# k first and v last in two layers, q's bias moved to VectorE, fewer waits at the start, and new issue orders, in an eight-layer transformer stack

## The chip, the cores and the metric

The kernel runs on all 8 cores of one Trainium2 chip. There are 32 sequences; each core takes 4 of them and works alone, with every parameter on each core. The metric is the device time of the slowest core, in microseconds (us).

## What is computed

x has shape [32, 256, 128]. The reference adds eight layers to it, one after the other, each fed by a layer norm without weights (`ln`):

```python
x = x + attn_a(ln(x), w_q, w_k, w_v, w_o)     # a: 16 heads of 8, 4 kv heads; rms norm of q, k; rotary; tanh cap 50; causal
x = x + ffn0(ln(x), ...)                      # f1: x @ base.T + b, plus low-rank experts by top-2 router
x = x + attn_b(ln(x), ...)                    # b: own layer norm, rotary, full softmax attention, own residual
x = x + ffn0(ln(x), ...)                      # f2: as f1
x = x + deltanet(ln(x), Wq, Wk, Wv, Wb, ...)  # d, s, r: 8 heads of 16; k /= |k|; v = silu(x Wv); beta = sigmoid(x Wb);
                                              #    S += beta k (v - k S), o = q S, token by token; layer norm of o
x = x + ffn1(ln(x), ...)                      # g1: attention over the 16 heads of one token, then 8 gated experts
x = x + hawk(ln(x), ...)                      # h: gated linear recurrence, decay exp(-8 softplus(lambda) sigmoid(.))
x = x + ffn1(ln(x), ...)                      # g2: as g1
```

In ffn1, with `rms` as its norm: `q = rms(x) @ Wq + bq`, `kv = (rms(x) @ Wdown + bdown) @ Wup + bup`, and for each token `att = softmax(q k^T / sqrt(8))` over heads. All arithmetic is float32 apart from three-part bfloat16 splits of q and k for the scores of a and b.

## The kernel before

**Lanes and issue orders.** Each of a core's 4 sequences is a lane with its own buffers, its own semaphores and two of the 8 PSUM banks, `ps[:, 2*lane : 2*lane+2]`; `half(0..3)` are the four 256-column halves of these banks. A layer is a generator for each engine that yields between its steps. `run` walks the digits of `ORDER[eng]`: digit 2 issues the next step of lane 2 on that engine. So the five strings of `ORDER` fix, engine by engine, how the four lanes interleave. Each engine works strictly in that order, and a step that waits for a semaphore holds back everything behind it, of every lane. The number after `yield` is a due time for whoever writes the orders; the kernel doesn't use it.

**Start.** SP issues the loads in this order: tokens of lane 0, first constants, columns, tokens of lanes 1 to 3, first weights (a_q to a_o), the other constants, the bias rows (`consts_in` reaches 32 with these two), the other weights. GpSimd (POOL) fills rows 32 to 64 of the four KX with ones (`ones_made`), and then in `a_layer` clears parts of `bands` lane by lane, in the order 1, 3, 2, 0, before it does anything of a k. VectorE (DVE) clears the four VX, makes the eps columns, `ident_b`, the decay of the h layer (with three activations of ScalarE, ACT) and the masks. The block of TensorE (PE) waits for first constants, `made` and all four `ones_made` before its first matmul; ACT waits for `made` and `dec`.

**a layer.** After the norm: PE makes q and q2 (the rotated partner), then v into `half(2)`; DVE copies v into VX (`a_vx`), which frees `half(2)` for k and k2. ACT squares q and k, DVE turns k and then q by the rotary tables, PE takes the means of the squares (`a_ms`), ACT turns them into factors (`a_rms`), DVE scales k (`a_kf`) and q and splits q in three. k is split by ACT, POOL, ACT, POOL (`a_k_high`, `a_k_rest`, `a_k_middle`, `a_k_parts`). SP stores the parts in DRAM and loads them again in another layout (`a_kx`, `a_qx`), and with both in place the 16 score products, caps, exponentials, masks and value products of that lane run (`pe_attend`, `act_attend`). The cap is a tanh from another table set than Ln, so ACT loads a table whenever a step of another kind stands between those of a.

**b layer.** The same with 16 k heads; before the exponentials DVE takes the maximum of each score row (L763, 16 reductions a lane).

**d and s layers.** PE makes k, v, beta's logits and q; ACT copies q, squares k, and works out both sigmoids in six activations (`d_sigmoids`, L815 to L820); then PE sums the squares of k, DVE writes v twice (L832) and guards the norm, ACT makes its inverse root (L824, L825), DVE scales k. `s_layer` is the chunked delta rule: small products in the 32 x 32 corners of the array (`pairs`, L869), an inverse of 16 x 16 blocks on DVE (L909 to L923), round trips through DRAM for the gram matrix and the inverse, and a chain of 15 steps PE to DVE (L942).

**g layers.** After the norm PE makes the latent (L1083, `half(1)`) and, for each of two token tiles, q as tokens by channels into `half(0)`: first the bias, as a product of a row of ones with the row `g_bq` (L1086), then q itself on top (L1087). ACT adds the bias of the latent (L1145) and copies q out of PSUM into `qf` (L1146). PE makes k and v into `half(2)` and `half(3)` (L1093), DVE multiplies q with k for all pairs of heads (L1065, 128x2048), sums (L1188, L1190), and later the same with v (L1071, L1206).

## Time and profile before

| | |
|---|---|
| median of 3 runs | 632.38 us (631.35 to 634.72) |
| the profiled execution | 632.14 us |
| its span, slowest core (core 2) | 630.4 us |
| spans of the 8 cores | 623.3 to 630.4 us, granted clock 0.810 to 0.831 |
| busy: PE, DVE, ACT, POOL | 482.7, 383.0, 333.5, 120.7 us |
| weight loads of PE (beside its matmuls) | 317.5 us |
| table loads of ACT | 15, 19.2 us |

The page of the profile gives a span in 40 equal slices with the busy tenths of each engine; the windows view does the same for stretches of one's own choosing; the chain of waits follows the work that ended last back to the start; the lines view groups instructions by source line with their mean duration. L numbers are lines of the kernel before. A PE that is busy isn't a PE at its peak, since matmuls overlap.

### The profile page before, as it was taken

To read this page: it belongs to the slowest core of one execution; us is meant where nothing else is said; L and a number is where in the kernel's file an instruction comes from. 1 tells how busy PE (TensorE), PEld (TensorE's weight loads), DVE (VectorE), ACT (ScalarE), POOL (GpSimd) and SP (SyncE) were. 2 spreads that over 40 slices of the span, in tenths; PEclk is the share of its full clock that TensorE was granted. 3 is DMA by queue.
4 is the path that set the end of the run, shared out by engine and by line. 5 is a ranking of instruction groups with operands and counts; after the bars stand their busy time and mean duration, and the time that the engine had idled before them with its cause. 6 is when DMAs were issued, how large, how long until landed. Compare 5 with 4: busy or idle time off the path is not lost.

```text
span 630.4 us, 15131 instructions; the slowest of 8 cores (623.3 to 630.4 us)
## 1 busy us (share of the span) xinstructions
PE 482.7 (77%) x6552; PEld 317.5 (50%) x6552; DVE 383.0 (61%) x854; ACT 333.5 (53%) x698; POOL 120.7 (19%) x96
## 2 busy tenths in 40 slices
PE   4746878786677888886776856888989978738797
PEld 3413345454243433555554655656667656425576
DVE  5660001285975742665563855499997499799950
ACT  3557998641234667563232001232689998714466
POOL 9924673310023554410000000000000000000000
PEclk9955888997778998987565565777999997759999
DMA  7355000017044000111202100000000000000001
GB/s 181 136 136 115 1 3 1 2 33 168 2 103 100 3 3 2 19 20 20 29 21 30 21 4 4 3 1 1 2 0 1 1 1 1 1 0 1 1 1 33
DMA packets 33870, 18.96 MB, mean 30 GB/s; under 512 B 19148, under 2 KB 32652, under 8 KB 32972
## 3 DMA queue, kind: packets, MB, share of 16 engines
q1 hardware_dynamic: 33804, 18.00, 12.7%
q8 instruction: 51, 0.84, 0.6%
q14 instruction: 15, 0.12, 0.1%
HBM read 11.18 MB, written 6.72 MB: 28 GB/s over the span
## 4 chain that ended last, share of the span: by engine, by line
PE 38%; DVE 28%; ACT 15%; DMA 9%; issue 7%; POOL 2%; SPq 1%; DVEq 0%; ACTq 0%; POOLq 0%
PE ps L869 6%; PE ps L476 4%; DVE bands L1071 4%; DVE bands L1065 4%; PE ps L449 3%; DMA bands<-q_out 3%; PE ps L338 3%; PE ps L1122 3%; PE ps L341 2%; DVE arena L763 2%; PE ps L1138 2%; PE ps L1102 2%; ACT arena L501 2%; ACT arena L499 2%; ACT arena L492 2%
## 5 line engine op out<-in xcount | busy, mean ns | idle before, releaser
L449 PE MATMUL ps<-bands 128*128 128x256 bf16 (+1 forms) x256 | 49.3, 297 | 29.5 <-ACT arena L492 10.0
L501 ACT ACTIVATE arena<-ps,eps 128x512 f32<-128x512 f32 x64 | 42.1, 684 | 33.5 <-PE ps L449 33.4
L1166 ACT ACTIVATE bands<-ps,eps,small 128x128 f32<-128x128 f32 x128 | 47.9, 455 | 12.3 <-PE ps L1122 10.9
L763 DVE TENSOR_REDUCE arena<-ps 128x2 f32<-128x512 f32 x64 | 41.5, 686 | 15.8 <-PE ps L716 15.2
L785 POOL TENSOR_TENSOR arena<-arena 128x512 f32<-128x512 f32 x32 | 41.1, 1301 | 48.9 <-PE ps L476 38.9
L449 PEld LDWEIGHTS ps<-bands 128*128 128x128 bf16 x256 | 19.4, 106 | 60.2 <-issue 19.0
L869 PE MATMUL ps<-arena,bands 32*32 32x16 f32 (+1 forms) x1984 | 35.4, 212 | 15.7 <-DVE arena L942 8.1
L618 POOL TENSOR_TENSOR arena<-arena,const_sb 128x512 f32<-128x512 f32 x32 | 39.8, 1273 | 39.4 <-ACT arena L499 39.4
L869 PEld LDWEIGHTS ps<-arena,bands 32*32 32x32 f32 x1984 | 30.0, 135 | 26.9 <-issue 15.5
L1102 PEld LDWEIGHTS ps<-const_sb,bands 128*128 128x128 f32 x256 | 35.9, 214 | 8.6 <-DVE bands L1206 5.8
L1122 PE MATMUL ps<-w_sb,arena 128*128 128x512 f32 x64 | 35.3, 637 | 5.9 <-ACT bands L1166 4.9
L1065 DVE TENSOR_TENSOR bands<-arena,ps 128x2048 f32<-128x2048 f32 x16 | 35.8, 2282 | 6.4 <-PE ps L1093 6.4
L1102 PE MATMUL ps<-const_sb,bands 128*128 128x128 f32 x256 | 37.3, 300 | 3.1 <-DVE bands L1206 3.0
L514 DVE TENSOR_TENSOR arena<-ps,arena 128x256 f32<-128x256 f32 x8 | 3.3, 422 | 58.6 <-ACT arena L509 58.6
L476 PE MATMUL ps<-arena,VX 128*32 128x256 f32 (+1 forms) x512 | 35.8, 395 | 3.9 <-POOL arena L618 3.6
L338 PE MATMUL ps<-x,const_sb 128*128 128x256 f32 x64 | 25.4, 494 | 16.3 <-DVE x L1322 8.0
L716 PE MATMUL ps<-bands 128*128 128x256 bf16 x128 | 27.8, 326 | 12.4 <-DVE arena L763 6.8
L341 PE MATMUL ps<-arena,const_sb 128*128 128x256 f32 x88 | 32.5, 459 | 6.0 <-ACT arena L347 2.7
L1071 DVE TENSOR_TENSOR bands<-VX,ps 128x2048 f32<-128x2048 f32 x16 | 36.5, 2279 | 0.1
L869 PE MATMUL ps<-bands 32*32 32x32 f32 (+1 forms) x1504 | 29.8, 244 | 7.1 <-issue 6.7
L492 ACT ACTIVATE arena<-ps 128x384 f32<-128x384 f32 x64 | 28.7, 492 | 12.1 <-PE ps L449 11.8
L869 PEld LDWEIGHTS ps<-bands 32*32 32x32 f32 x1504 | 26.2, 141 | 11.6 <-issue 11.4
(271 smaller groups left out, 1036.5 us busy)
## 6 DMA issues: line engine op xcount, KB each, us to landing
bands<-q_out SPq DMA_DIRECT2D x8, 384.0 KB, 5.3
w_sb<-weights_dram SPq DMA_DIRECT2D x1, 2284.0 KB, 17.5
q_out<-arena SPq DMA_DIRECT2D x8, 192.0 KB, 2.6
bands<-k_out SPq DMA_DIRECT2D x4, 384.0 KB, 5.7
const_sb<-consts_dram SPq DMA_DIRECT2D x1, 1360.0 KB, 9.4
q_out<-arena SPq DMA_DIRECT2D x8, 128.0 KB, 2.6
k_out<-arena SPq DMA_DIRECT2D x4, 192.0 KB, 2.5
x<-x_dram_in SPq DMA_DIRECT2D x4, 128.0 KB, 4.2
```

The lines of the kernel that those rows point to most:

```text
L338: pe.matmul(half(2), K("center"), src, start=True, stop=True).then_inc(sem(ph + "centered"), 1)
L341: pe.matmul(half(3), K("mean"), sq, start=True, stop=True).then_inc(sem(ph + "variance"), 1)
L449: ins = pe.matmul(ps[:, BANK, t * SEQ:(t + 1) * SEQ - lo], KX[:, hk, t * P:(t + 1) * P], QX[:, h, lo:SEQ], start=True, stop=True)
L476: ins = pe.matmul(ps[STRIP * g:STRIP * (g + 1), BANK + 1, (where - 2) * SEQ + lo:(where - 1) * SEQ], lhs, rhs, start=(i == 0 and t == 0 an ...
L501: act.activation(PR[:, n % RING, 0:width], scores, ACT.Exp, scale=scale, bias=ZERO)\
L763: e.tensor_reduce(neg_max[:, :, n], ps[:, BANK + n % 2, :].rearrange("p (t k) -> p t k", t=TT), AX_X, ALU.max, negate=True).then_inc(sem(" ...
L869: ins = pe.matmul(out[two], lhs[two], rhs[two], skip_group_check=True, **flags)
L1065: return eng_.tensor_tensor(products[t].rearrange("p (h g d) -> p h g d", h=HEADS, g=HEADS), q_tok[:, t].unsqueeze(2).broadcast_to([P, HEA ...
L1071: return eng_.tensor_tensor(products[t].rearrange("p (g h d) -> p g h d", g=HEADS, h=HEADS), scores[:, t].rearrange("p h g -> p g h").unsq ...
L1102: ins = e.matmul(half(1)[:, t * P:(t + 1) * P], products[t][:, n * P:(n + 1) * P], K("ident"), start=(t == 0 and n == 0), stop=(n == sums ...
L1122: e.matmul(ps[:, BANK + 1, :], xn[:, t * P:(t + 1) * P], W("g_e", quad * 4 * P, (quad + 1) * 4 * P), start=True, stop=True)\
L1166: ins = e.activation(gated[:, r, n, :], ps[:, BANK + 1, n * P:(n + 1) * P], ACT.Identity, bias=ZERO, scale=small[:, 3, expert:expert + 1])
```

## The change

1. **a layer.** PE makes k and k2 first (into `half(2)` and `half(3)`), then q and q2; v comes after `a_rms`, into `half(2)`. ACT squares k before q. The mean of k's squares waits for `a_k_turned`, that of q's for `a_q_squared`. ACT signals k's factor as `a_rms_k` and q's as `a_rms`, and DVE scales k on the first. The copy of v into VX comes after the split of q. Scores wait for `ones_made` as well.
2. **Start.** PE's block waits for the first constants alone, ACT's for nothing. DVE makes the eps columns first, then clears VX, then waits for the first constants. `ident_b`, half of the decay and the masks are made in the DVE step behind lane 0's copy of v; ACT's part of the decay comes behind lane 0's f1 exponential, and DVE ends it in lane 0's d layer.
3. **d and s layers.** PE makes k, then q and beta, and v behind `s_even`. ACT squares k as soon as k is there; beta's Ln and Exp lie between those of the norm; the three activations of v come in the s layer behind `s_odd`, and DVE's two writes of v and the transposition of KV behind `s_reads`.
4. **g layers.** The bias matmuls and the row of ones are gone. q goes to `half(3)` behind `x1`; the latent has its own signal and no longer waits for q; DVE adds `g_bq` while it takes q out of PSUM (`q_kept`), in place of ACT's copy; k and v wait for `q_kept`, as they overwrite `half(3)`. DVE makes xn before x1, and ACT the factor for xn first.
5. **Orders.** All five strings of `ORDER` are new. DVE issues 861 instructions instead of 854, ACT 694 instead of 698, PE 16 fewer products.

```diff
@@ a_layer, PE
+                    e.matmul(half(2, 32), W("a_k"), xn, start=True, stop=True)
+                    e.matmul(half(3, 32), W("a_k2"), xn, start=True, stop=True).then_inc(sem("a_k"), 1)
+                    yield 7
                     e.matmul(half(0), W("a_q"), xn, start=True, stop=True)
                     e.matmul(half(1), W("a_q2"), xn, start=True, stop=True).then_inc(sem("a_q"), 1)
-                    yield 7
+                    yield 11
+                    e.wait_ge(*after("a_k_turned"))
+                    e.wait_ge(consts_in, 32)
+                    e.matmul(half(3, 32), K("kv_mean", 32), tb[0:32, :], start=True, stop=True)
+                    yield 12
+                    e.wait_ge(*after("a_q_squared"))
+                    e.matmul(half(2), K("head_mean"), sq, start=True, stop=True).then_inc(sem("a_ms"), 1)
+                    yield 14
+                    e.wait_ge(*after("a_rms"))
                     for t in range(TT):
                         ins = e.matmul(half(2)[:, t * 32:(t + 1) * 32], xn[:, t * P:(t + 1) * P], W("a_v"), start=True, stop=True)
...
@@ g_layer, PE
-                    if L == "g1_":
-                        e.wait_ge(row_made, 2)
-                        e.wait_ge(*after("g_ones"))
-                    e.matmul(half(1, LATENT), W("g_down"), xn, start=True, stop=True)
+                    e.matmul(half(1, LATENT), W("g_down"), xn, start=True, stop=True).then_inc(sem(L + "latent"), 1)
                     yield 10
+                    e.wait_ge(*after(L + "x1"))
                     for t in range(TT):
-                        e.matmul(half(0)[:, t * P:(t + 1) * P], ones_row[:, :], R("g_bq")[0:1, :], start=(t == 0), stop=False, skip_group_check=True)
-                        ins = e.matmul(half(0)[:, t * P:(t + 1) * P], xn[:, t * P:(t + 1) * P], W("g_q"), start=False, stop=True, skip_group_check=True)
+                        ins = e.matmul(half(3)[:, t * P:(t + 1) * P], xn[:, t * P:(t + 1) * P], W("g_q"), start=True, stop=True)
                     ins.then_inc(sem(L + "qd"), 1)
                     yield 12
-                    e.wait_ge(*after(L + "x1"))
...
                     e.wait_ge(*after(L + "down"))
+                    e.wait_ge(*after(L + "q_kept"))
@@ g_layer, ACT
-                    e.activation(latent[0:LATENT, :], half(1, LATENT), ACT.Identity, bias=C("g_bdown", rows_=LATENT))
-                    e.activation(qf, half(0), ACT.Copy).then_inc(sem(L + "down"), 1)
+                    e.activation(latent[0:LATENT, :], half(1, LATENT), ACT.Identity, bias=C("g_bdown", rows_=LATENT)).then_inc(sem(L + "down"), 1)
@@ g_layer, DVE
+                    yield 11
+                    e.wait_ge(*after(L + "qd"))
+                    e.tensor_tensor(qf.rearrange("p (t c) -> p t c", t=TT), half(3).rearrange("p (t c) -> p t c", t=TT),
+                                    R("g_bq").unsqueeze(1).broadcast_to([P, TT, P]), ALU.add).then_inc(sem(L + "q_kept"), 1)
@@ s_layer, DVE (the same step gone from d_layer, and the transposition from the top of s_layer)
+                    yield 4
+                    e.wait_ge(*after("d_sigmoids"))
+                    for i in range(2):
+                        ins = e.scalar_tensor_tensor(KV_t[:, :, 2 + i, :], half(1).rearrange("p (c t) -> p c t", c=CHUNKS), odd_even[:, i:i + 1],
...
@@ block.tensor, block.scalar
             pe.wait_ge(first_consts_in, 16)
-            pe.wait_ge(made, 4 + LANES)
-            pe.wait_ge(ones_made, LANES)
             run(pe, "pe")
...
-            act.wait_ge(columns_in, 16)
-            act.wait_ge(first_consts_in, 16)
-            act.wait_ge(made, 4 + LANES)
...
-            act.wait_ge(dec, 3)
             run(act, "act")
```

## Rows read from the trace of the kernel before

**Rows 1.** Windows view, core 2: start and end us, length, then the columns named.
```profile
core 2: us, PE busy (x) PEld busy (x) DVE busy (x) ACT busy (x) POOL busy (x), PEclk, DMA share, GB/s
42.00:127.00 85.00, 63.20 (x678) 34.08 (x682) 10.07 (x43) 69.36 (x114) 40.42 (x33) 0.78 0.14 30
155.00:175.00 20.00, 14.02 (x57) 5.91 (x56) 18.89 (x39) 3.81 (x9) 1.34 (x2) 0.67 0.05 12
280.00:400.00 120.00, 85.31 (x3440) 66.38 (x3430) 65.05 (x188) 27.19 (x63) 0.00 (x0) 0.59 0.11 17
400.00:603.00 203.00, 164.69 (x1173) 119.36 (x1174) 177.14 (x244) 126.06 (x277) 0.00 (x0) 0.87 0.00 1
```
**Rows 2.** Timeline, start to 32 us: start, length, engine, line, count [idle before, releaser].
```profile
0.75 7.12 POOL L1404 MEMSET bands<- 32x2048 f32 x4 [0.29 <-POOLq L1557]
...
5.54 0.57 DVE L1421 CAST ident_b<-const_sb 128x128 bf16<-128x128 f32 x1 [0.33 <-DMA const_sb<-consts_dram]
...
8.12 1.09 PE L522 MATMUL ps<-const_sb,x 128*128 128x128 f32 x4 [8.12 <-POOL bands L1404]
...
25.95 3.51 POOL L608 MEMSET bands<- 64x4096 f32 x1
...
29.55 0.81 POOL L401 TENSOR_TENSOR arena<-arena 32x256 f32<-32x256 f32 x1
30.88 1.01 POOL L404 TENSOR_TENSOR arena<-arena 32x256 bf16<-32x256 f32 x1 [0.53 <-ACT arena L396]
```
**Rows 3.** The chain of waits, 42 to 60 us: start, length, what.
```profile
42.05 3.85 DMA bands<-q_out
...
55.60 2.69 issue
```
**Rows 4.** Lines view by form: busy us, mean ns of one, idle before.
```profile
L236 ACT ACT_TABLE_LOAD x15 | 19.2, 1283 | 2.5 <-PE ps L449 1.5 <-PEq L1557 0.8
L763 DVE TENSOR_REDUCE arena<-ps 128x2 f32<-128x512 f32 x64 | 41.5, 686 | 15.8 <-PE ps L716 15.2
L376 DVE TENSOR_TENSOR arena<-ps,arena 128x256 f32<-128x256 f32 x20 | 8.3, 421 | 34.3 <-ACT arena L355 34.2
L1086 PE MATMUL ps<-row_sb,ones_row 1*128 1x128 f32 x32 | 9.6, 387 | 0.0
L1146 ACT ACTIVATE arena<-ps 128x256 f32<-128x256 f32 x8 | 2.9, 364 | 0.0
```
**Rows 5.** Timeline of ACT around one table load.
```profile
90.61 0.47 ACT L492 ACTIVATE arena<-ps 128x384 f32<-128x384 f32 x1
91.10 1.28 ACT L236 ACT_TABLE_LOAD   x1
92.40 0.84 ACT L508 ACTIVATE arena<-ps,eps 128x256 f32<-128x256 f32 x2
```
**Rows 6.** The chain of waits, 130 to 240 us, its shares by line.
```profile
by line: DMA bands<-q_out 15.4%; DVE arena L763 13.0%; PE ps L716 7.4%; ACT arena L501 6.9%; PE ps L476 6.4%; PE ps L449 5.5%; issue 4.9%; DMA bands<-arena 4.9%; DMA q_out<-arena 4.8%; DMA k_out<-arena 3.4%; SPq L412 2.0%; SPq L417 1.6%; PO
```
**Rows 7.** The chain of waits in the d layer of the last lane.
```profile
318.67 0.88 DVE bands L832 x2
...
319.96 0.44 DVE arena L840
...
320.42 0.52 ACT arena L824
...
320.96 0.52 ACT arena L825
```
**Rows 8.** The chain of waits in the g layers, 350 to 538 us.
```profile
350.12 0.72 PE ps L1086 x2
350.85 0.72 PE ps L1087 x2
351.57 0.72 PE ps L1086 x2
...
402.58 0.41 PE ps L1086 x2
403.00 0.42 PE ps L1087 x2
...
405.17 1.10 PE ps L1093 x4
```
**Rows 9.** The view of waits: who waited for whom, us in all, times, longest.
```profile
DVE bands L1065 <- PE ps L1093: 6.4, 5, 4.7
```

More of the change, by code:

```diff
@@ L807, in d_layer @@
+                    e.matmul(half(1), W("d_v"), xn, start=True, stop=True).then_inc(sem("d_v"), 1)
                 if eng == "act":
                     yield from act_norm(e, 0, "d_", e=EPS5)
+                    yield 6.5
+                    e.wait_ge(*after("d_k"))
+                    e.activation(sq, half(0), ACT.Square).then_inc(sem("d_k_squared"), 1)
                     yield 7
-                    e.wait_ge(*after("d_kvbq"))
+                    e.wait_ge(*after("d_qb"))
                     e.activation(KQ[:, :, 1, :], half(2).rearrange("p (c t) -> p c t", c=CHUNKS), ACT.Copy)
-                    e.activation(sq, half(0), ACT.Square)
@@ L1009, in s_layer @@
                     e.activation(KV_t[:, :, 1, :], KQ[:, :, 0, :], ACT.Identity, bias=ZERO, scale=odd_even[:, 1:2]).then_inc(sem("s_odd"), 1)
+                    yield 1
+                    e.wait_ge(*after("d_v"))
+                    use_table(e, LN_EXP_SET)
+                    yield from link(e, "act", e.activation(ta, half(1), ACT.Exp, scale=-1.0, bias=ZERO))
+                    yield from link(e, "act", e.activation(ta, ta, ACT.Ln, bias=ONE))
+                    e.activation(tb, ta, ACT.Exp, scale=-1.0, bias=ZERO).then_inc(sem("d_sigmoids"), 1)
                     yield 2
```

247 lines of the change are left out of this document (123 added, 124 removed).

## The prediction, made before the changed kernel ran

> **What bounds the kernel now.** I read the windows view first, for each engine's share stage by stage. No engine is the bound throughout [rows 1]. From 42 to 127 us the a attention runs: ACT is busy for 69.4 of 85 us and DVE for 10.1. From 155 to 175 us it is the other way round: DVE, which takes the row maxima of b, is busy for 18.9 of 20 us and ACT for 3.8. From 280 to 400 us the delta layers run: nobody is above 71%, the granted clock of PE is 0.59, near the lower of its two levels, and the time is latency. From 400 to 603 us the g and h layers run: DVE is busy for 177.1 of 203 us and PE for 164.7, ACT for 126.1. Then I read the timeline of the start, for what the first matmul waits for; the chain of waits, for which pieces of each stage lie on the path; and the lines view, for the price of one instruction. The reader is to see two things: the four lanes go through a and b nearly in step, so that stages bound by different engines don't overlap, and the last third is shared between DVE and PE.
>
> **The sum** starts from the profiled execution, 632.14 us, which is 0.24 us below the median of the three runs. Its span is 630.4 us and 1.7 us lie around it. I leave those alone.
>
> **1. The start: 0 (from -2.6 to 0).** The first matmul comes at 8.12 us because four memsets of POOL end at 7.87, while the first constants are there at 5.54 [rows 2]. So lane 0 can begin up to 8.12 - 5.54 = 2.6 us earlier. But POOL does its clearing in the same lane order in both orders, lane 0 last, and ends it at 25.95 + 3.51 = 29.46 us; the first thing it does of a k is the rest of lane 0 at 29.55 [rows 2]. None of these memsets waits for PE. So lane 0's parts of k, its stores and loads, and its first scores stay where they are. SP now puts lane 0's load of k ahead of lane 1's stores and its load of q behind them, which moves nothing by more than some tenths. The masks that leave the start cost DVE about 2.4 us after lane 0's copy of v, in a stretch where DVE will be full but POOL, not DVE, holds lane 0.
>
> **2. The other lanes of a: -2.7 (from -4.7 to 0).** What k first gives is that lanes 2 and 3 have their k ready while POOL is still clearing. At 42 to 60 us the chain has a stretch of 2.69 us in which PE waited for nothing that is shown [rows 3]; it ends when the q of lane 2, which SP stored behind lane 3, is in. In the new order of SP lane 2 is complete before lane 3 begins, so this goes. The upper end is ACT's whole idle time there, 4.7 us (13.3 busy of 18, by the windows view of 42 to 60 us); the other end is that lane 1's load, now behind lane 2's stores on SP, takes it back (its transfer is 3.85 us [rows 3]).
>
> **3. The stagger and its table loads: -1.4 (from -9.2 to +6.4).** Counted through the digits, lane 0 ends the a attention earlier in every queue (its output product is PE's instruction 244 instead of 314) and lane 3 later (DVE's 197th instead of 137th for its attention output). b's row maxima of lanes 0 and 1 thereby fall into the stretch in which ACT is full and DVE idle. On the chain from 130 to 240 us these maxima hold 13.0% of 110 us = 14.3 us, and the loads of q another 15.4% = 16.9 us [rows 6]. The price: ACT goes to and fro between the sets more often. The new order has 19 table loads instead of 15, and the four extra cost 4 x 1.283 = 5.1 us [rows 4]. Up to the end of lane 3's a attention ACT has 174 instructions instead of 165, four of them loads, the other five worth 1.3 us by the means of the lines view: 6.4 us more. If all row maxima hide and the loads are paid, -14.3 + 5.1 = -9.2; if nothing hides, +6.4. I take the middle, -1.4, as no row is nearer to either end.
>
> ACT's timeline around a load shows no more than the load: the activation before it ends at 91.08, the load runs from 91.10 to 92.38, and the next activation starts at 92.40 [rows 5]. The Trainium skill speaks against this change here: its page "ScalarE: Activation LUTs", section "What ACT_TABLE_LOAD costs", adds a drain of about 1.38 us to each switch. By it the four would cost 10.6 us and the sum would be 5.5 us higher, 630.8; the trace disagrees, with 0.02 us on either side of the load.
>
> **4. d and s: -1.0 (from -2.4 to +0.4).** The three activations of v's sigmoid (about 0.5 us each, as L824) and DVE's two writes (0.88) stood ahead of the norm of k. On the chain of the last lane the writes are there, between the loaded gram matrix of another lane and L840, L824, L825 [rows 7]. All of it, 1.5 + 0.9 = 2.4 us, is gained if lane 3's gram matrix starts that much earlier and nothing else holds it; they are still due, behind the gram products, where the trip through DRAM covers them. The other end is the Ln of beta, which now stands in front of k's root with about 0.45 us. The new waits on `s_even` and `d_v` queue PE's product of v ahead of nothing of its own lane.
>
> **5. The bias of q leaves PE: -4.7 (from -9.6 to 0).** 32 recorded products, 9.6 us busy [rows 4]. On the chain they stand in five of the eight g passes: twice 0.72 us in the pass at 350 us, where the clock is low, and twice 0.41 us in those at 402, 451, 500 and 537 us [rows 8], which shows the first pass and one product of the second. 1.44 + 4 x 0.82 = 4.7 us. That is what I take; 9.6 would need all eight, and 0 that DVE is the bound wherever they stood.
>
> **6. DVE takes q out of PSUM: +1.7 (from 0 to +3.4).** No row shows this instruction. The nearest is a 128x256 operation of PSUM and SBUF, L376, 421 ns [rows 4]. 8 x 0.42 = 3.4 us. They fall into the stretch where DVE is 87% busy [rows 1]; I count half. ACT's copy, 8 x 0.364 = 2.9 us [rows 4], I count at nothing: ACT has 77 idle us in that stretch, and the copy isn't on the chain in it. The latent no longer waits for q on ACT, but k and v wait for `q_kept` instead, of about the same length.
>
> **7. DVE's new wait: +1.3 (from 0 to +5.5).** `q_kept` waits for PE, and right behind it DVE waits for k and v, which PE can start only when `q_kept` is done and which take 1.10 us [rows 8]. What is queued behind it on DVE is every other lane. In four or five of the eight passes the new order has nothing between `q_kept` and the products of its lane. 5 x 1.1 = 5.5 us at most; before, DVE waited 6.4 us in five places for the same products [rows 9], so much of it replaces an old wait. I take about one of the five.
>
> Sum: 0 - 2.7 - 1.4 - 1.0 - 4.7 + 1.7 + 1.3 = -6.8, and 632.14 - 6.8 = 625.3 us.
>
> **The rivals.**
> *A, the stagger pays more.* If the row maxima mostly hide (-9.2 in place of -1.4), the sum gives 617.5 us. For it: ACT is busy for 3.8 of 20 us where DVE is full, and the reverse 40 us earlier [rows 1]. Against it: lane 3 does its delta layer as late in DVE's queue as before (its last state is instruction 641 of 861, was 640 of 854), and behind it DVE has 6 us more to do.
> *B, no change.* In the last third DVE is the bound, so step 5 gives nothing (+4.7 against the sum), and step 3 comes out at about zero (+1.4): 631.4 us. For it: 177 of 203 us [rows 1].
> *C, slower, at `q_kept`.* DVE bounds the g layers and every new instruction and wait there is paid: 3.4 + 5.5 = 8.9 us, and step 5 gives nothing; with steps 1 to 4 at -5.1 this is 632.1 + 3.8 = 635.9 us. It decides if DVE waits more than some 8 us in all for L1093's products and the new operation, while PE isn't full.
> *D, slower, in a.* Lane 3's attention ends 6.4 us later and nothing of b hides; step 2 is lost as well: -6.8 + 7.8 + 2.7 = +3.7, 635.8 us. It shows as a later first row maximum of lane 3.
> That the change doesn't do at the start what its words say (an earlier first matmul that moves nothing) is step 1 itself, and in the sum.
>
> **How the numbers follow.** The forecast, with all steps near their values (620 to 629): 0.40. A: 0.17. B (629.2 to 635.5): 0.22. C: 0.11. D: 0.10. A measurement of this kernel can tell about 0.5%, 3.2 us, from no change: faster means below 629.2 us and slower above 635.5. Faster: 0.40 + 0.17 = 0.57; within 0.5%: 0.22; slower: 0.21. The range goes from 613, below A's value by what steps 2 and 5 can add, to 637, a little above C and D. It leaves out the outer part of A and of C and D, about 2 in 10.
>
> **What would show it.** Step 1: the first matmul near 5.6 us, POOL's first k still at 29.5, the first scores at 41 to 42 us. Step 2: no PE wait of over 1 us between 50 and 60 us. Step 3: 19 table loads, and L763 at work before 127 us with ACT less idle from 140 to 180 us. Step 4: for each lane the gram products about 2 us sooner behind `d_xn`. Steps 5 to 7: no L1086, PE's busy time less by 8 to 10 us, the new DVE operation at about 0.42 us, and DVE's waits for L1093 and for L1087 together at most 3 us above the old 6.4. I am wrong if the a attention of lane 3 ends more than 7 us later without b's maxima hidden, or if DVE's idle time from 400 us on grows by more than the bias gives.

## The result, and the profile of the changed kernel

The changed kernel takes **612.33 us** (609.93 to 612.83, 4 runs) against 632.58 us for the kernel before in the same comparison: ratio 0.966, 95% interval 0.9626 to 0.9699. On another chip it took 612.9 us, ratio 0.9656 (0.9626 to 0.9686). Single executions fall into a slower state, in which the cores of one die show a lower clock, and the times and ratios here leave these out (one of six on that other chip). I had predicted 625.3 us, and 613 at the lowest. "After" is this kernel; its lines have other numbers (L763 is now L791, L869 L897, L1065 L1104, L1093 L1132).

One sentence of the section on the change has to be put right: DVE issued xn ahead of x1 in the kernel before, too; what is new is that the list of signals has them in that order, so that whoever waits for xn no longer waits for x1 as well.

The page of after, its engines, its slices and its chain:

```profile
span 610.8 us, 15084 instructions; the slowest of 8 cores (601.6 to 610.8 us)
PE 471.5 (77%) x6520; PEld 304.4 (50%) x6520; DVE 401.0 (66%) x861; ACT 335.8 (55%) x694; POOL 120.3 (20%) x96
...
PE   6825788777989888879756787797789786985887
PEld 3412444433634343555543576664466464663765
DVE  4790002758759977562358978639996899969940
ACT  3546999941666488412432120145687887861455
...
PE 33%; DVE 33%; ACT 15%; DMA 10%; issue 6%; POOL 1%; SPq 1%; DVEq 0%; ACTq 0%; POOLq 0%
```

DVE is busy for 401.0 us, 18.0 more than before, in a span that is 19.6 us shorter: its idle time fell from 630.4 - 383.0 = 247.4 to 610.8 - 401.0 = 209.8 us, by 37.6. The windows view from 400 us to the end says when, before (core 2) and after (core 0):

```profile
400.00:640.00 240.00, 188.57 (x1322) 137.98 (x1322) 182.46 (x262) 143.00 (x323) 0.00 (x0) 0.89 0.01 3
```
```profile
400.00:640.00 240.00, 166.95 (x1000) 120.67 (x998) 162.50 (x233) 134.86 (x300) 0.00 (x0) 0.92 0.01 3
```

From 400 us on DVE is idle for 630.4 - 400 - 182.5 = 47.9 us before and for 610.8 - 400 - 162.5 = 48.3 us after. So DVE waits no less behind 400 us than it did. The gain is that 20.0 us less of its work is left at 400 us, about the 19.6 us by which the span is shorter. The rest of the document asks where DVE stopped waiting ahead of that. The windows view of core 0, for the stretches of [rows 1]:

```profile
42.00:127.00 85.00, 63.99 (x660) 34.42 (x660) 21.88 (x75) 72.34 (x122) 40.19 (x34) 0.84 0.21 43
155.00:175.00 20.00, 16.72 (x131) 10.06 (x130) 15.95 (x43) 14.40 (x30) 9.04 (x8) 1.00 0.01 2
280.00:400.00 120.00, 90.20 (x2984) 67.16 (x2985) 78.68 (x185) 31.64 (x74) 0.00 (x0) 0.67 0.07 12
400.00:603.00 203.00, 162.41 (x970) 116.98 (x969) 162.50 (x233) 131.61 (x292) 0.00 (x0) 0.91 0.01 1
```

DVE does 11.8 us more than before from 42 to 127 us and 13.6 more from 280 to 400, and 14.6 less from 400 to 603 (third busy column). ACT has 14.4 us of work where it had 3.8 (155 to 175). The same is seen in the row maxima of b alone, by the windows view cut down to their line, before (L763) and after (L791):

```profile
127.00:160.00 33.00, 6.27 (x10) 0.82 0.41 96
```
```profile
127.00:160.00 33.00, 18.45 (x28) 0.79 0.31 62
```

28 of 64 maxima have begun by 160 us instead of 10. The lanes tell the same. The times below are the ends of single DVE instructions in the timelines of the two profiled executions, for lanes 0, 1, 2 and 3:

| end of | before, us | after, us |
|---|---|---|
| a attention | 94, 95, 108, 131 | 84, 99, 122, 149 |
| f2 layer | 229, 262, 276, 295 | 208, 230, 278, 299 |
| inverse (s layer) | 271, 308, 329, 356 | 245, 267, 328, 355 |
| last of 15 states | 328, 381, 406, 435 | 297, 343, 396, 411 |
| g1 layer | 454, 475, 496, 515 | 419, 449, 483, 502 |
| g2's sum of x and x1 | 547, 591, 605, 614 | 525, 551, 584, 595 |

Before, lanes 0 and 1 went through a together. Now lane 0 leads, and by f2 lanes 0 and 1 are 21 and 32 us earlier, while lanes 2 and 3 are 2 to 4 us later. Lane 3, the last one, is still level with before at its inverse. It gains 24 us from there to its last state (80 us before, 56 after); at the end of g1 13 of these are left, and in h and g2 it gains some 6 more. The Trainium skill names the pattern in "Perfetto Trace Analysis", section "Optimization Strategy": where the most contended engine changes over time, "performance may be improved by interleaving those regimes". The windows of this trace agree in kind: DVE does 21.9 instead of 10.1 us of work where ACT is full (42 to 127 us). That this alone isn't enough is shown below.

### The profile page after: what moved, and what is told of

Its sections match the earlier page's. It is cut to its first block, busy times and chain, and to the rows that moved or that the text cites. A ratio compares the mean times of both kernels' runs of the same rounds, so it can differ in the third digit from the quotient of the medians.

```text
span 610.8 us, 15084 instructions; the slowest of 8 cores (601.6 to 610.8 us)
## 1 busy us (share of the span) xinstructions
PE 471.5 (77%) x6520; PEld 304.4 (50%) x6520; DVE 401.0 (66%) x861; ACT 335.8 (55%) x694; POOL 120.3 (20%) x96
## 4 chain that ended last, share of the span: by engine, by line
PE 33%; DVE 33%; ACT 15%; DMA 10%; issue 6%; POOL 1%; SPq 1%; DVEq 0%; ACTq 0%; POOLq 0%
PE ps L897 5%; DVE bands L1104 4%; DVE bands L1110 4%; PE ps L476 4%; PE ps L1141 4%; DMA bands<-q_out 3%; PE ps L1161 3%; PE ps L337 2%; DVE VX L1233 2%; ACT arena L492 2%; PE ps L449 2%; DMA gram_out<-arena 2%; ACT bands L1204 2%; ACT L235 2%; DVE VX L1231 2%
## 5 line engine op out<-in xcount | busy, mean ns | idle before, releaser
L449 PE MATMUL ps<-bands 128*128 128x256 bf16 (+1 forms) x256 | 47.4, 282 | 24.6 <-ACT arena L492 10.6
L897 PE MATMUL ps<-arena,bands 32*32 32x16 f32 (+1 forms) x1984 | 34.3, 202 | 20.3 <-DVE arena L975 13.6
L1161 PE MATMUL ps<-w_sb,arena 128*128 128x512 f32 x64 | 41.3, 732 | 10.1 <-ACT bands L1204 10.0
L791 DVE TENSOR_REDUCE arena<-ps 128x2 f32<-128x512 f32 x64 | 41.7, 686 | 7.4 <-PE ps L744 7.0
L897 PEld LDWEIGHTS ps<-arena,bands 32*32 32x32 f32 x1984 | 27.1, 122 | 37.6 <-issue 18.7
L449 PEld LDWEIGHTS ps<-bands 128*128 128x128 bf16 x256 | 18.0, 102 | 54.2 <-ACT arena L492 20.0
L1141 PE MATMUL ps<-const_sb,bands 128*128 128x128 f32 x256 | 39.2, 313 | 3.6 <-DVE bands L1249 3.6
L1104 DVE TENSOR_TENSOR bands<-arena,ps 128x2048 f32<-128x2048 f32 x16 | 35.9, 2282 | 5.8 <-PE ps L1132 5.8
L476 PE MATMUL ps<-arena,VX 128*32 128x256 f32 (+1 forms) x512 | 38.4, 402 | 1.1 <-POOL arena L813 0.6
L744 PE MATMUL ps<-bands 128*128 128x256 bf16 x128 | 25.5, 299 | 8.6 <-DMA bands<-q_out 4.4
L897 PE MATMUL ps<-bands 32*32 32x32 f32 (+1 forms) x1504 | 25.4, 226 | 7.4 <-issue 3.9
L897 PEld LDWEIGHTS ps<-bands 32*32 32x32 f32 x1504 | 22.1, 129 | 12.5 <-issue 11.3
```

The costliest lines, as they stand in the source:

```text
L449: ins = pe.matmul(ps[:, BANK, t * SEQ:(t + 1) * SEQ - lo], KX[:, hk, t * P:(t + 1) * P], QX[:, h, lo:SEQ], start=True, stop=True)
L476: ins = pe.matmul(ps[STRIP * g:STRIP * (g + 1), BANK + 1, (where - 2) * SEQ + lo:(where - 1) * SEQ], lhs, rhs, start=(i == 0 and t == 0 an ...
L791: e.tensor_reduce(neg_max[:, :, n], ps[:, BANK + n % 2, :].rearrange("p (t k) -> p t k", t=TT), AX_X, ALU.max, negate=True).then_inc(sem(" ...
L897: ins = pe.matmul(out[two], lhs[two], rhs[two], skip_group_check=True, **flags)
L1104: return eng_.tensor_tensor(products[t].rearrange("p (h g d) -> p h g d", h=HEADS, g=HEADS), q_tok[:, t].unsqueeze(2).broadcast_to([P, HEA ...
L1141: ins = e.matmul(half(1)[:, t * P:(t + 1) * P], products[t][:, n * P:(n + 1) * P], K("ident"), start=(t == 0 and n == 0), stop=(n == sums ...
```

## The experiments

Each time is a median, each ratio is to the kernel before as it ran beside it, with its 95% interval. No kernel leaves part of the computation out; those with throwaway work say so. "Above after" is the difference to the 612.33 us of after. The runs stand on different chips, on which the kernel before took 631.4 to 634.5 us, so such a difference between two of them can be off by 2 or 3 us; the table behind the last run has the differences by the ratios as well.

**Code or orders alone.** The first two kernels set the old code against the new orders.

```diff
 ORDER = dict(
-    pe=("01010231230010132102132323123230000110010100000012013202010000011101121001023010111100123112321220120220112"
+    pe=("00013213102021312203012123013320000010101200000012003123000000210312101000010112112312210001011132122200"
...
@@ bare steps, so that the numbers of steps agree
+                    yield 11
...
```

> The code of the kernel before with the five order strings of the changed kernel. Steps that the old code lacks (the kept q, the later v) became empty steps, in the a layer the old steps were laid over the new slots, and one step on ScalarE was moved by one place. Theory O, the issue orders bring the gain by spreading the lanes: at most 620 us, at least 60% of the 20 us. Theory C, the rewritten steps bring it (bias, k first, start): 628 to 636 us, as the orders alone do little. A mishap of the laying over would show in the a layer only, as lane 0's attention output later than the 84 us of the changed kernel.

672.85 us, ratio 1.067 (1.0618 to 1.0716).

```diff
 ORDER = dict(
-    pe=("00013213102021312203012123013320000010101200000012003123000000210312101000010112112312210001011132122200"
+    pe=("01010231230010132102132323123230000110010100000012013202010000011101121001023010111100123112321220120220112"
...
```

> The changed code with the order strings of the kernel before. New steps stand right beside the step they belong to (the kept q before its products, v's sigmoid before the copied gram matrix, v of all lanes before the first scores). Theory O: 625 to 634 us, a gain of 0 to 7 us from the shorter steps. Theory C: 612 to 618 us.

645.41 us, ratio 1.022 (1.0189 to 1.0256). Both theories fall twice. The orders alone cost 41 us, the steps alone 13, both together gain 20.

**The d and s layers.** The kernel after with the old layers:

```diff
@@ d_layer, ACT (and PE's product of v, DVE's writes, the transposition: as before the change)
+                    e.activation(ta, half(1), ACT.Exp, scale=-1.0, bias=ZERO)
                     yield from link(e, "act", e.activation(beta_sb, half(3, DH), ACT.Exp, scale=-1.0, bias=eps[0:DH, 2:3]))
+                    e.activation(ta, ta, ACT.Ln, bias=ONE)
...
@@ d_layer, PE
-                    e.wait_ge(*after("d_k_squared"))
-                    e.matmul(half(1), K("head_sum"), sq, start=True, stop=True).then_inc(sem("d_norm2"), 1)
+                    e.wait_ge(*after("d_sigmoids"))
+                    e.matmul(half(3), K("head_sum"), sq, start=True, stop=True).then_inc(sem("d_norm2"), 1)
```

> The changed kernel, with the d and s layers of the kernel before (v made with k, its sigmoid, and the two writes of v ahead of the norm of k). Two steps of TensorE moved by one place. Theory of step 4, this is worth about 1 us: 612 to 615 us. Rival, the delta layer of the last lane is on the path with all it holds and the earlier gram matrix starts a long chain sooner: 4 us slower or more.

629.17 us, ratio 0.995 (0.9926 to 0.9975): 16.8 us slower than after, where my step 4 had 1.0. DVE's timeline, first of this kernel, then of after, at lane 0's d layer:

```profile
217.98 0.19 DVE L797 TENSOR_TENSOR arena<-arena 128x32 f32<-128x32 f32 x1
221.80 0.88 DVE L862 SCALAR_TENSOR_TENSOR bands<-ps,odd_even,arena 128x256 f32<-128x256 f32 x2 [3.63 <-ACT arena L850]
...
226.54 0.42 DVE L880 TENSOR_TENSOR arena<-ps,arena 128x256 f32<-128x256 f32 x1 [2.13 <-ACT arena L855]
...
251.41 0.88 DVE L862 SCALAR_TENSOR_TENSOR bands<-ps,odd_even,arena 128x256 f32<-128x256 f32 x2 [6.00 <-ACT arena L850]
```
```profile
217.02 0.19 DVE L797 TENSOR_TENSOR arena<-arena 128x32 f32<-128x32 f32 x1
...
218.21 0.42 DVE L867 TENSOR_SCALAR arena<-ps 128x256 f32<-128x256 f32 x1
...
220.26 0.42 DVE L872 TENSOR_TENSOR arena<-ps,arena 128x256 f32<-128x256 f32 x1 [1.32 <-ACT arena L852]
```

DVE's writes of v (L862) stand at the head of its queue and wait 3.63 us for the sigmoids of lane 0, and 6.00 us at 251 us for those of lane 1, with lane 0's inverse stuck behind them. Lane 0 ends its inverse at 260 us instead of 245, and from their last states on all lanes are 15 to 18 us late. Three hypotheses of what in the old layer does it: ACT's time, v made early at all, DVE's place of the writes. First ACT's time, as throwaway work in two places:

```diff
@@ d_layer, ACT, ahead of beta's first Exp (second kernel: in the s layer behind s_gram_kept)
+                    junk = arena[:, 19 * SEQ:20 * SEQ].bitcast(BF16)
+                    for spare in (junk[:, 0:SEQ], junk[:, SEQ:2 * SEQ], x1[:, :]):
+                        e.activation(spare, xn, ACT.Exp, bias=ZERO)
```

> The kernel after with three throwaway exponentials (128x256, about 0.5 us each) put into ACT's step of the d layer, ahead of beta's first exponential: where the kernel before worked on v. PE, DVE and all orders as in the kernel after. The theory after the run with the old d and s layers (617 to 629 us, +17): what costs is not the work but that DVE stands still at the head of its fixed order until the d layer of a lane has gone through ACT. The old steps lengthen that way by some 4 us a lane (three activations 1.5, PE 0.5, two writes 0.9, transposition 1.25), so 1.5 of 4 us should give +4 to +8: 616 to 620 us. Rival, ACT's work counts wherever it stands: the same as the run with the activations placed late, within 1 us. Rival, ACT is not on that way: under 614.

612.82 us, ratio 0.969 (0.9648 to 0.9723): nothing that can be told.

> The same three throwaway exponentials, placed in the s layer behind the copy of the gram matrix, where DMA and DVE carry the lane on. Way through d theory: 612 to 614.5 us. Rival, ACT's work counts wherever it stands: as the run with them placed early, 616 to 620.

614.36 us, ratio 0.972 (0.9662 to 0.9771). My theory that a lane's way through ACT is what counts falls; the three exponentials (0.45 us each) lengthened DVE's wait for ACT from 1.32 to 2.14 us at lane 0, and that was made up. Next, v made early:

```diff
@@ d_layer, PE
                     e.wait_ge(*after("d_k_squared"))
+                    e.matmul(half(1), W("d_v"), xn, start=True, stop=True).then_inc(sem("d_v"), 1)
+                    e.wait_ge(*after("d_q_kept"))
-                    e.matmul(half(1), K("head_sum"), sq, start=True, stop=True).then_inc(sem("d_norm2"), 1)
+                    e.matmul(half(2), K("head_sum"), sq, start=True, stop=True).then_inc(sem("d_norm2"), 1)
@@ d_layer, ACT: v's Exp, Ln, Exp here, gone from s_layer
```

> The kernel after with v's product and its three activations back in the d layer, ahead of the norm's logarithm; the sum of k's squares moves to the half of q and waits for the copy of q, but not for the sigmoids, and DVE writes v as late as in the kernel after. ACT's way in d gets some 1.5 us longer a lane, as with the throwaway exponentials (612.8), and the norm about 1 us. If the old layer is dear because the norm's product and DVE wait for the sigmoids: 612 to 617 us. If it is dear because v is made early at all: 622 to 630, like the run with the whole old layer (629).

614.73 us, ratio 0.973 (0.9681 to 0.9784): 2.4 us above after, and the intervals overlap. And the same with DVE's writes moved back:

```diff
@@ d_layer, DVE (gone from s_layer)
                     yield 8
+                    e.wait_ge(*after("d_sigmoids"))
+                    e.wait_ge(masks_made, 5)
+                    for i in range(2):
+                        ins = e.scalar_tensor_tensor(KV_t[:, :, 2 + i, :], half(1).rearrange("p (c t) -> p c t", c=CHUNKS), odd_even[:, i:i + 1],
...
```

> As the kernel with v early, and DVE's two writes of v back at their old place, ahead of the guard of the norm, where DVE waits for the sigmoids. If DVE's wait at the head of its fixed order carries the 17 us of the old layer: 622 to 630 us. If the 17 us come from PE's wait for the sigmoids ahead of the norm's product: within 3 us of the kernel with v early.

626.37 us, ratio 0.991 (0.9883 to 0.9943): 11.6 us more, by the place of two 0.44 us operations. The groups of these writes in the lines view, in the kernel with v early, with the writes first, and with the whole old layer:

```profile
L923 DVE SCALAR_TENSOR_TENSOR bands<-ps,odd_even,arena 128x256 f32<-128x256 f32 x8 | 3.5, 477 | 0.0
```
```profile
L866 DVE SCALAR_TENSOR_TENSOR bands<-ps,odd_even,arena 128x256 f32<-128x256 f32 x8 | 3.5, 479 | 9.3 <-ACT arena L852 9.3
```
```profile
L862 DVE SCALAR_TENSOR_TENSOR bands<-ps,odd_even,arena 128x256 f32<-128x256 f32 x8 | 3.5, 479 | 10.3 <-ACT arena L850 10.3
```

The work is 3.5 us in all three; DVE's idle time ahead of it is 0, 9.3 and 10.3 us. Nearly all of the last is at lanes 0 and 1 (3.63 and 6.00 us). In the kernel before it was 0.9 us in all: there the old order has other work of DVE ahead of these writes. So the new layer in the old order should bring nothing:

```diff
@@ before, d_layer and s_layer as in after; new steps right behind their old neighbours in ORDER
```

> The kernel before with the new d and s layers alone; the new steps put into the old orders right behind their old neighbours (v's product ahead of the gram products, v's activations ahead of the gram copy, v's writes and the transposition behind the reads). If steps and orders only pay together: 629 to 637 us. If the new steps gain by themselves what they gain in the kernel after: 615 to 620. If the 13 us that new steps in the old orders lost lie in d and s: 638 or more.

633.9 us, ratio 1.001 (0.9989 to 1.0039). It brings nothing, as the first case said.

**The a layer and the start.** The kernel after with the old a layer (q first, v in the middle, one signal for both factors):

```diff
@@ a_layer, PE
-                    e.matmul(half(2, 32), W("a_k"), xn, start=True, stop=True)
-                    e.matmul(half(3, 32), W("a_k2"), xn, start=True, stop=True).then_inc(sem("a_k"), 1)
-                    yield 7
                     e.matmul(half(0), W("a_q"), xn, start=True, stop=True)
                     e.matmul(half(1), W("a_q2"), xn, start=True, stop=True).then_inc(sem("a_q"), 1)
...
```

> The kernel after with the a layer of the kernel before (q first, v in the middle, one signal for both factors), in the new orders. The old code in the new orders took 672.9 us, 60.6 more than the kernel after; v first and the bias on PE are 16.8 and 5.4 of them. If the parts add up, the a layer is the other 38: 645 to 652 us. If only what was lost by the end of a stays (22 us for lane 3): 630 to 638. If later stages take it back: below 622.

628.31 us, ratio 0.992 (0.9888 to 0.9958): 16.0 us, between the second case and the third. Every lane's a attention ends 14 to 16 us later (97.5 us for lane 0, 165.6 for lane 3), and the end comes 15 us later: what is lost in a is never made up, and nothing is added. The groups of DVE's product of k with its factor in the lines view, before, in after and with the old layer, show where it is lost:

```profile
L596 DVE TENSOR_TENSOR arena<-arena 32x256 f32<-32x256 f32 x4 | 1.6, 411 | 1.6 <-ACT arena L571 1.6
```
```profile
L592 DVE TENSOR_TENSOR arena<-arena 32x256 f32<-32x256 f32 x4 | 1.6, 411 | 2.1 <-ACT arena L571 2.0
```
```profile
L598 DVE TENSOR_TENSOR arena<-arena 32x256 f32<-32x256 f32 x4 | 1.6, 412 | 15.8 <-ACT arena L572 15.8
```

DVE stands at the head of its queue and waits 15.8 us for ACT's factor, in four waits, where it waited 1.6 us in the old kernel and 2.0 in after. This is the shape of the d layer once more. The sum fits the 16.0 us, but no run takes this wait away alone.

The old start, in which PE waits for the memsets again:

```diff
             pe.wait_ge(first_consts_in, 16)
+            pe.wait_ge(made, 6 + LANES)
+            pe.wait_ge(ones_made, LANES)
             run(pe, "pe")
```

> The kernel after with PE's first matmul waiting again for all the memsets. My step 1 (the scores of lane 0 hang on POOL, not on the first matmul): 611.5 to 613.5 us. Rival, an earlier first matmul is worth what it is earlier (some 2.5 us): 614 to 616.

616.3 us, ratio 0.975 (0.9703 to 0.9804): 4.0 us above after, 3.4 above its second measurement; the interval lies above both of after's, by little. My step 1 is wrong. The timeline of after has the first matmul, the end of POOL's memsets, POOL's first k, and the first scores:

```profile
3.83 0.69 PE L522 MATMUL ps<-const_sb,x 128*128 128x128 f32 x2 [3.83 <-DMA const_sb<-consts_dram]
...
25.81 3.51 POOL L626 MEMSET bands<- 64x4096 f32 x1
...
29.41 0.66 POOL L400 TENSOR_TENSOR arena<-arena 32x256 f32<-32x256 f32 x1
...
42.05 0.48 PE L449 MATMUL ps<-bands 128*128 128x256 bf16 x2 [1.55 <-DMA bands<-q_out]
```

and that of the kernel with the late start has the last two so:

```profile
32.68 0.96 POOL L400 TENSOR_TENSOR arena<-arena 32x256 f32<-32x256 f32 x1 [3.36 <-ACT arena L392]
...
45.58 0.48 PE L449 MATMUL ps<-bands 128*128 128x256 bf16 x2 [3.63 <-DMA bands<-q_out]
```

With the new a layer in the new order, ACT's high part of lane 0's k comes at 28.9 us, just as POOL gets free. A late start moves it to 32.6 us, and POOL is then the one that waits, 3.36 us. Before the change POOL did hold lane 0, as I had read; the new order has used up that slack.

**The bias of q.** The kernel after with the bias back on PE and ACT's copy of q:

```diff
@@ g_layer, PE
-                    e.matmul(half(1, LATENT), W("g_down"), xn, start=True, stop=True).then_inc(sem(L + "latent"), 1)
+                    e.matmul(half(1, LATENT), W("g_down"), xn, start=True, stop=True)
                     yield 10
-                    e.wait_ge(*after(L + "x1"))
                     for t in range(TT):
+                        e.matmul(half(0)[:, t * P:(t + 1) * P], ones_row[:, :], R("g_bq")[0:1, :], start=(t == 0), stop=False, skip_group_check=True)
...
```

> The changed kernel, with only the bias of q back on TensorE (a row of ones times the bias row, ScalarE copies q out of PSUM). Theory as in step 5 to 7 of the prediction: the bias matmuls cost 4.7 us, the operation and waits of VectorE 3.0 us, so this is 1 to 3 us slower than the changed kernel, 613 to 615. Rival, the g layers are bound by VectorE: 3 us faster or more, under 610. Rival, TensorE bounds them: 5 to 10 us slower.

617.72 us, ratio 0.978 (0.9747 to 0.9806): 5.4 us above after (4.8 above its second measurement). In the kernel before, the change of the g layers alone, DVE's step two places behind x1's:

```diff
@@ before, g_layer as in after
+                    e.wait_ge(*after(L + "qd"))
+                    e.tensor_tensor(qf.rearrange("p (t c) -> p t c", t=TT), half(3).rearrange("p (t c) -> p t c", t=TT),
+                                    R("g_bq").unsqueeze(1).broadcast_to([P, TT, P]), ALU.add).then_inc(sem(L + "q_kept"), 1)
```

> The kernel before with the bias of q moved to DVE alone; the new DVE step stands two places behind x1's in the old order. If the bias is worth on PE what it is worth in the kernel after (5.4 us): 626 to 629. If the old orders lose it at the new wait: 632 to 640 us. My prediction's steps 5 to 7 said 630.7.

637.8 us, ratio 1.010 (1.0051 to 1.0144). The same edit is worth about 5 us in one order and costs about 5 in the other (637.8 - 633.2 = 4.6 by the medians, 6.2 by the ratio). DVE's waits for PE's q, k and v (the view of waits: us in all, times, longest) in after, with the bias back, and in this kernel:

```profile
DVE bands L1104 <- PE ps L1132: 5.8, 5, 2.0
...
DVE arena L1223 <- PE ps L1123: 3.7, 5, 1.3
```
```profile
DVE bands L1106 <- PE ps L1134: 15.0, 5, 5.2
```
```profile
DVE arena L1183 <- PE ps L1083: 6.3, 4, 2.6
...
DVE bands L1064 <- PE ps L1092: 3.6, 3, 1.4
```

In after DVE waits 9.5 us and adds for 3.3; with the bias back it waits 15.0 us. In the old order the change takes the waits from 6.4 [rows 9] to 9.9 us and adds 3.4 us of work: 6.9 us together, of the size of what the time shows. To see whether PE's or DVE's time counts, each was given throwaway work:

```diff
@@ g_layer, PE
-                    for t in range(TT):
+                    for t in (0, 1, 0, 1):
                         ins = e.matmul(half(3)[:, t * P:(t + 1) * P], xn[:, t * P:(t + 1) * P], W("g_q"), start=True, stop=True)
```

> The kernel after with q's two products issued twice in both g layers: 32 more products of PE (0.39 us each at most, by the kernel before), in the place where the bias products stood. If the 5.4 us that the bias costs on PE are PE's time: 616 to 619 us. If they are the later signal of the latent (in the kernel with the bias back the latent waits for q's products): 612 to 614.

614.56 us, ratio 0.972 (0.9669 to 0.976), with 11.5 instead of 6.6 us of PE at this line.

```diff
@@ g_layer, DVE
                     e.wait_ge(*after(L + "qd"))
+                    e.tensor_tensor(tc.rearrange("p (t c) -> p t c", t=TT), half(3).rearrange("p (t c) -> p t c", t=TT),
+                                    R("g_bq").unsqueeze(1).broadcast_to([P, TT, P]), ALU.add)
```

> The kernel after with DVE's addition of the bias done twice (once into a spare tile): 16 more operations... of 0.42 us, two a lane in all, 3.3 us in 8 calls. If DVE bounds the g layers: 615 to 616 us, all of the 3.3 us. If PE does: 612 to 613.5.

615.13 us, ratio 0.972 (0.9678 to 0.9762); the operations added are 8, not 16, with 3.3 us. By the times the 4.9 us of PE cost 1.7 to 2.2 us and the 3.3 us of DVE 2.2 to 2.8; by the ratios it is 3.5 and 3.9 us, and both intervals touch those of after. So anything from nothing to all of either is possible, and which of the two engines bounds the g layers stays open. It stays open, too, how much of the bias's price is PE's time (8.5 us of products) and how much the later signal of the latent, which would fit the longer wait of 15.0 us: no run separates them.

**Where the new orders gain.** The kernel after with its orders put together from both: steps up to f2 in one order, steps from d on in the other.

```diff
@@ ORDER: up to f2 as in after, from d on as in before, merged by the times at which steps begin
```

> The kernel after; on every engine the steps of the first four layers (to f2) stand in the order of the kernel after, those from the d layer on as in the kernel before, merged by the times at which the steps begin in the two. The whole kernel in the new orders takes 612.3 us, in the old ones 645.4. If the new orders gain by the spread of the lanes up to f2 (lanes 0 and 1 are 20 to 30 us earlier, lane 3 is not): 612 to 622 us. If they gain by the order from d on: 635 to 650. If they only gain together: both this one and the other half above 630.

645.88 us, ratio 1.020 (1.015 to 1.0258).

```diff
@@ ORDER: up to f2 as in before, from d on as in after
```

> The other half: the steps up to f2 in the order of the kernel before, those from d on as in the kernel after. By the spread of the lanes up to f2: 635 to 650 us. By the order from d on: 612 to 622. Only together: above 630.

648.96 us, ratio 1.026 (1.0211 to 1.0305). With the old orders throughout, the same steps took 645.4 us, so neither half gains anything by itself. (Neither merged order was fitted to its kernel: another order behind f2 might use the lead.) The ends of DVE's instructions, lanes 0 to 3, show how the first half is lost:

| end of | new up to f2, old behind | old up to f2, new behind |
|---|---|---|
| f2 layer | 209, 235, 279, 311 | 230, 264, 286, 308 |
| layer norm ahead of d | 216, 247, 283, 315 | 243, 270, 320, 341 |
| inverse | 251, 301, 332, 358 | 282, 307, 362, 390 |
| last state | 331, 386, 409, 444 | 330, 378, 431, 446 |

On the left, lanes 0 and 1 arrive as early as in after (209 and 235 us), and by their last states they are where the old order has them (331 and 386; 328 and 381 before). A lead is waited away if the order behind it doesn't take it up. On the right, lane 2 arrives as before (286) and is held 34 us for that norm, as the new order has steps of lanes 0 and 1 in front of it on DVE.

One more theory was that lane 3's chain of states sets the end: 47.7 us long before, with 38.4 us of other lanes' DVE work between its steps, and 33.5 us after, with 16.9. So the kernel before, with that chain alone moved up in its queues:

```diff
@@ before, ORDER: lane 3's steps from s_state.1 to s_state.15 as if they took 0.7 of their time
```

> The kernel before, with nothing but its orders changed: on every engine lane 3's steps of its chain of 15 states stand earlier, as if the chain took 0.7 of its time; everything else keeps its place. In the kernel before this chain took 47.7 us on DVE, with 38.4 us of other lanes' DVE work between its steps; in the kernel after 33.5 us with 16.9. If the kernel after is faster because lane 3's chain, as the last one, sets the end: a last state some 10 us earlier and 621 to 627 us. If what counts is how much of DVE's and PE's other work is done by then, which this order only puts behind the chain: an earlier last state and 629 to 636 us.

644.2 us (639.39 to 647.42), ratio 1.013 (1.0044 to 1.0209). In this execution the chain begins 6 us later than before and takes 42.9 us, so the last state comes at 436 instead of 435 us; lanes 2 and 3, 6 us late ahead of it, end their r layer 13 and 14 us late. Both cases fail, the first clearly: a shorter last chain gains nothing when the others pay for it.

The last kernel is after itself, as a base for the small differences.

> The kernel after once more, unchanged, on another chip, as the base for the small differences (2.2 to 5.4 us) of the single parts. If its ratio to the kernel before holds from chip to chip: 0.963 to 0.970, 610 to 614 us. If it moves by as much as those differences: above 0.972, and they say nothing.

612.9 us, ratio 0.966 (0.9626 to 0.9686). The first case holds. The differences to after, in us, by the times (to 612.33) and by the ratios (to 0.9659, the mean of after's two, times 632.5 us):

| taken back or added | by times | by ratios |
|---|---|---|
| the a layer | 16.0 | 16.7 |
| the d and s layers | 16.8 | 18.4 |
| the bias | 5.4 | 7.4 |
| the start | 4.0 | 6.0 |
| v early, writes late | 2.4 | 4.7 |
| v early, writes first | 14.0 | 16.1 |
| all steps (old code, new orders) | 60.5 | 63.8 |

The large ones stand either way, and so does the 11 to 12 us between the two kernels with v early, which ran on the same chip.

## Why the prediction was wrong

**What came as said.** The direction; 19 table loads of 1283 ns; ACT fuller from 140 to 180 us (21.5 us busy, 8.5 before); the first k on POOL at 29.4 and the first scores at 42.05 us; the new operation at 417 ns; DVE's waits for q, k and v 3.1 us longer (I had at most 3). Two smaller signs missed: the first matmul came at 3.83 us instead of 5.6, and PE's busy time fell by 11.2 us instead of 8 to 10. ACT's timeline around a load shows again nothing but the load:

```profile
79.46 1.57 ACT L499 ACTIVATE arena<-arena,eps 128x1536 f32<-128x1536 f32 x1
81.07 1.28 ACT L235 ACT_TABLE_LOAD   x1
82.36 0.47 ACT L508 ACTIVATE arena<-ps,eps 128x256 f32<-128x256 f32 x1
```

The drain of 1.38 us that the Trainium skill gives in "ScalarE: Activation LUTs", section "What ACT_TABLE_LOAD costs", is not seen here; the sum by it, 630.8 us, was farther off than mine.

**Step 4 failed: -1.0 (from -2.4 to +0.4), measured -16.8** in the new orders and nothing in the old. I summed the old steps on the last lane's chain (1.5 + 0.9 us) and wrote what was late next in that lane. The cost sits elsewhere: DVE's writes of v make it wait at the head of its fixed queue for ACT's sigmoids, above all in lanes 0 and 1, with the work of other lanes behind them. The kernel with the writes first shows 11.6 of the 16.8 us; PE's wait of the norm for the sigmoids (3.2 and 3.3 us of idle time at lanes 0 and 1, by PE's timeline) is the likely rest, not shown alone. In the kernel before DVE waited only 0.9 us there, so its profile had no row with this price. What the new d layer gave was not less waiting than in the kernel before, but an order in which lanes 0 and 1 can follow closely.

**Step 1 failed: 0, measured -4.0 (-6.0 by the ratio).** The reading of the kernel before was right; that POOL would hold lane 0 in the new order, too, was not.

**Step 2: -2.7, not found.** The stretch of issue is gone (0.25 us at most), but a load of q now holds the chain for 7.73 us from 47.34 us on, PE waits 4.17 us for a load of q up to 52.34 us, lane 1's first exponentials come at 62.4 us instead of 54.1, and ACT is idle for 6.8 us from 42 to 60 us instead of 4.7. The loads took back more than the other end of my bounds, 0, allowed for; what that is worth in the time no run shows.

**Step 3: -1.4 (from -9.2 to +6.4).** The loads were right, the attention of lane 3 ends 18.5 us later, not up to 7, and the maxima hide after 127 us, not before it, and only in part: by the chain view they still hold 8.1% of the 110 us from 130 to 240 us, 8.9 us instead of 14.3. So the sign that I gave for being wrong (lane 3 over 7 us later and the maxima not hidden) is met in its first half. The price of the a layer was missing: 16.0 us for the old one in the new orders, nearly the size of DVE's wait for k's factor there. The term can't be separated from step 4, as the two halves of the orders show.

**Steps 5 to 7: -4.7 + 1.7 + 1.3 = -1.7, measured -4.8 to -7.4.** The sum was too small. The latent's wait for q, which I put at nothing, is a likely part of it, not shown alone.

**Rival A** (617.5 us, 0.17) was nearest, but by luck as much as by its mechanism: the maxima hid in part, and most of the rest came from waits that it doesn't name. I held against it that lane 3's last state is instruction 641 of DVE instead of 640. The place in a queue isn't a time: that instruction ended 24 us earlier. C's mechanism fits the old order, which pays about 5 us, but not this one.

**The form of the sum failed as well.** Taken back one by one, the parts cost 16.0 + 16.8 + 5.4 + 4.0 = 42.2 us, taken back together 60.5; put one by one into the old orders, the d and s layers gain nothing and the bias loses about 5 us. A sum of edits in the old order had no term for what an order fitted to them can do.

## What to carry to other kernels

Where queues are issued in a fixed order, look for the operation that stands at the head of an engine and waits for the longest chain of another; its price isn't in its duration, and may not be in its idle time either if the order was bent around it. Moving it away pays only with an order that takes up the slack, so steps and order have to be judged together. A stagger of independent lanes that puts one engine's stage beside another's gained here only with an order of the later stages that keeps the lead.

## What was not expected of the hardware

DVE's busy time rose by 18.0 us with only 3.3 us of new work. For each DVE instruction I took how much longer it ran than the shortest of its line and shape: for those that overlap with work of POOL this adds up to 5.5 us before and 17.1 after, for all others to 9.7 and 8.9. So 11.6 of the 18 us are operations that stretch beside POOL, nearly all with SBUF on both sides. Here the cast of q's high part, by the view of its line in before and after:

```profile
L385 DVE CAST arena<-arena x8: 275/286/746, 29.6 to 183.0; 128x256 bf16<-128x256 f32 x8
```
```profile
L384 DVE CAST arena<-arena x8: 293/492/2976, 26.5 to 186.7; 128x256 bf16<-128x256 f32 x8
```

The 2.98 us one runs from 26.50 to 29.48, POOL's memset to 29.32. Not every such operation stretches: this sum of two SBUF tiles ran beside the same memset, just ahead of the cast.

```profile
26.17 0.40 DVE L588 TENSOR_TENSOR arena<-arena 128x256 f32<-128x256 f32 x1
```

Further on in the timeline of after:

```profile
236.14 0.42 DVE L375 TENSOR_TENSOR arena<-ps,arena 128x256 f32<-128x256 f32 x1
236.44 2.52 POOL L813 TENSOR_TENSOR arena<-arena 128x512 f32<-128x512 f32 x2 [1.95 <-PE ps L476]
...
237.16 1.92 DVE L949 TENSOR_TENSOR arena<-arena 128x64 f32<-128x64 f32 x2
```

The two small products take 1.92 us instead of some 0.4 and end at 239.08, 0.12 us behind POOL. The Trainium skill has this in "SBUF — State Buffer", section "SBUF: two separate sides": DVE and GpSimd share a pair of ports under a lock that is held for a whole instruction, and "the other fully blocks"; on DVE's side it concerns operations in a 2-port perf mode, and those with two SBUF inputs only against a GpSimd operation that reads SBUF. The rows agree: the products (1.92 us) have two SBUF inputs and stand beside a product of POOL that reads SBUF, and the sum (0.40 us) stands beside a memset, which reads nothing. Which mode the cast ran in no row shows. I had counted nothing for it, though the stagger puts DVE's work of b beside POOL's of a.
